# Expert rows kept in 128-row pages handed out during routing, tiles loaded from a page table two at a time, weight loads issued by ScalarE

**Trace summary.** The page is one execution under the profiler, slowest core; times in us unless marked ns, Lnnn a source line. Parts: engine busy times, 40 slices in busy tenths (PEclk is TensorE's granted clock), DMA queues, the critical chain, the costliest instruction groups (busy, mean ns, idle before and its releaser), DMA issues.

```text
span 2694.1 us, 64296 instructions
## 1 busy us (share of the span) xinstructions
PE 2336.0 (87%) x12196; PEld 1992.1 (74%) x12197; DVE 1462.0 (54%) x4712; ACT 1259.9 (47%) x2706; POOL 943.4 (35%) x1015
## 2 busy tenths in 40 slices
PE   7998899999899999919898988688987889988990
PEld 6886588888688888718887777577876778877880
DVE  4455567777677777635444444444443444445446
ACT  3344566566556666514344434344443434444443
POOL 1221025445354454542332333233332333323332
PEclk9999999999999999959999999799998999989995
DMA  3233113233332333356767767686767686777667
GB/s 118 94 113 90 63 57 132 106 119 114 137 128 107 119 113 112 117 204 143 170 148 174 150 139 174 184 186 119 155 141 172 147 185 119 155 182 165 133 128 277
DMA packets 173370, 376.49 MB, mean 140 GB/s; under 512 B 21088, under 2 KB 21088, under 8 KB 173152
## 3 DMA queue, kind: packets, MB, share of 16 engines
q0 software_dynamic: 62816, 148.93, 27.8%
q1 hardware_dynamic: 110464, 226.65, 26.6%
HBM read 182.68 MB, written 192.83 MB: 139 GB/s over the span
## 4 chain that ended last, share of the span: by engine, by line
DMA 19%; PE 14%; issue 10%; SPq 6%; DVE 3%; DVEq 3%; ACT 1%; ACTq 0%; another core or an unknown queue 0%; POOLq 0%; POOL 0%
DMA BIG<-sorted_rows 17%; PE bank L417 3%; PE bank L418 3%; PE bank L419 3%; PE bank L408 2%; DMA moe_sum<-X,aidx 2%; SPq L317 1%; DVEq L652 1%; SPq L342 1%; DVE WB L632 1%; SPq L306 1%; SPq L301 1%; PE bank L434 1%; SPq L307 1%; ACT BIG L544 1%
## 5 line engine op out<-in xcount | busy, mean ns | idle before, releaser
L1367 POOL DMA_INDIRECT moe_sum<-X,aidx x292 | 461.1, 1579 | 987.6 <-issue 571.6
L868 PE MATMUL bank<-WB,XH 128*128 128x512 f32 x1536 | 478.4, 393 | 0.0
L417 PE MATMUL bank<-WB,XL 128*128 x1168 | 435.0, 372 | 24.1 <-DVE XL L644 23.1
L418 PE MATMUL bank<-WB,XH 128*128 x1168 | 408.3, 350 | 0.0
L419 PE MATMUL bank<-WB,XH 128*128 x1168 | 407.9, 349 | 0.0
L868 PEld LDWEIGHTS bank<-WB,XH 128*128 128x128 f32 x1536 | 290.6, 189 | 60.0 <-issue 0.5
L408 PE MATMUL bank<-ident,BIG 128*128 128x128 f32 x1168 | 190.5, 287 | 161.7 <-DMA BIG<-sorted_rows 154.2
L868 PE MATMUL bank<-WB,XL 128*128 128x512 f32 x768 | 316.3, 412 | 10.8 <-DVE XL L1172 10.8
L868 PE MATMUL bank<-WB,SH 128*128 128x512 f32 x1024 | 318.9, 393 | 0.0
L408 PEld LDWEIGHTS bank<-ident,BIG 128*128 128x128 f32 x1168 | 134.4, 144 | 246.0 <-DMA BIG<-sorted_rows 214.1
L652 DVE SCALAR_TENSOR_TENSOR BIG<-BIG,bank x292 | 101.0, 346 | 391.8 <-ACT BIG L483 234.5
(11 more groups left out here) (179 smaller groups left out, 4425.1 us busy)
## 6 DMA issues: line engine op xcount, KB each, us to landing
BIG<-sorted_rows SPq DMA_DIRECT2D x293, 274.0 KB
sorted_rows<-BIG SPq DMA_DIRECT2D x65, 274.0 KB
X<-x_in SPq DMA_DIRECT2D x64, 256.0 KB, 2.8
RAW<-w_in SPq DMA_DIRECT2D x16, 768.0 KB
LATE<-w_in SPq DMA_DIRECT2D x16, 768.0 KB
moe_sum<-LATE SPq DMA_DIRECT2D x34, 256.0 KB, 3.0
LATE<-x_in SPq DMA_DIRECT2D x32, 256.0 KB
RAW<-wo_in SPq DMA_DIRECT2D x16, 512.0 KB, 3.5
```

What stands on the lines that cost most here:

```text
L417: nc.tensor.matmul(eu[s][:, 0:UP], XL[:, s, k, :], wh, start=k == 0, stop=False)
L418: nc.tensor.matmul(eu[s][:, 0:UP], XH[:, s, k, :], wh, start=False, stop=False)
L868: last = nc.tensor.matmul(ps, w, m, start=start and i == 0, stop=stop and i == len(terms) - 1)
L1367: nc.gpsimd.indirect_dma_start(acc_dram[:, :], bass.IndirectOffsetOnAxis(aidx[:, s:s + 1], 0), rows, None, compute_op=ALU.add).then_inc(s_ ...
```

**Starting point.**

- time, median of three: 2674.41 us
- profiled execution, its own time: 2695.88 us
- its span: 2694.1 us
- mean granted TensorE clock: 0.945
- TensorE matmuls, busy: 2336.0 us (87%)
- VectorE, busy: 1462.0 us (54%)
- ScalarE, busy: 1259.9 us (47%)
- GpSimd, busy: 943.4 us (35%)
- DMA of `sorted_rows` into SBUF in the chain that ended last: 17% of the span
- row loads, padding stores: 293, 65

**Computes.**

```python
x = x + layernorm(attention(layernorm(x)))        # linear attention, 16 heads
x = x + layernorm(moe(layernorm(x)))

def moe(x, wg, w1, v1, w2):                       # 32 experts, top 8, F = 192
    scores = softmax(x @ wg.T)
    weights, idx = top_k(scores, 8)
    weights = weights / sum(weights, -1)
    xs = x[tokens sorted by expert]               # 4096 * 8 = 32768 rows
    h = silu(ragged_dot(xs, w1)) * ragged_dot(xs, v1)
    return zeros.at[t_s].add(ragged_dot(h, w2) * w_s)
```

**Patch.** A row's place is now a page (128 rows) and an offset in it; an expert gets a new page when its last is full, counted over all 4096 tokens. The page numbers given out in each token tile are stored to DRAM, loaded back and turned, by compares and small products, into a table from tile number to DRAM row. SyncE loads tiles from that table, each of the two row buffers with a semaphore of its own. ScalarE issues the weight loads and splits the weights of e+2 after the last tile of expert e, as VectorE does. The cut diff:

```diff
-    sorted_dram = [nc.dram_tensor(f"sorted_rows{b}", (EXPERTS * CAP, ROW), f32, kind="Internal").ap() for b in range(BATCH)]
+    sorted_dram = nc.dram_tensor("sorted_rows", ((PAGES + 1) * PAGE, ROW), f32, kind="Internal").ap()
+    pages_dram = nc.dram_tensor("page_list", (TILES, EXPERTS, 2), f32, kind="Internal").ap()
...
+        def load_weights(eng, e, i):
+            to = raws[i]
+            eng.dma_start(to[:, 0:W13], w13_in[bass.ds(e, 1), :, :].rearrange("a p n -> p (a n)")).then_inc(s_ewr[i], 16)
+            eng.dma_start(to[:, W13:W13 + HID], w2_in[bass.ds(e, 1), 0:P, :].rearrange("a p n -> p (a n)")).then_inc(s_ewr[i], 16)
+            for h in range(2):
+                eng.dma_start(to[h * 64:(h + 1) * 64, W13 + HID:RAW_N],
+                              w2_in[bass.ds(e, 1), P:FFN, :].rearrange("a p n -> p (a n)")).then_inc(s_ewr[i], 16)
...
             def fill_pads(e, i):
...
+                row = sp.value_load(table[0:1, 2, bass.ds(e, 1)], min_val=0, max_val=PAGES * PAGE)
+                sp.dma_start(sorted_dram[bass.ds(row, P), :], padrow[:, 0, :]).then_inc(s_fill[i], 16)
+
-            def load_rows(g, src):
+            def load_rows(g, s):
+                row = sp.value_load(at_tile[0:1, 2, bass.ds(g + 2, 1)], min_val=0, max_val=PAGES * PAGE)
                 sp.wait_ge(s_T, g + 1)
                 sp.wait_ge(s_wr, g + 1)
-                sp.wait_ge(s_ld, 16 * g + 16)
                 stand(sp)
-                parity = g & 1
-                sp.dma_start(BIG[:, at(XR, parity, ROW, ROW)], src).then_inc(s_ld, 16)
+                sp.dma_start(xr[:, s, :], sorted_dram[bass.ds(row, P), :]).then_inc(s_ld[s], 16)
...
+            sp.wait_ge(s_pst, 16 * TILES)
+            for q in range(4):
+                sp.dma_start(listed[q * EXPERTS:(q + 1) * EXPERTS, :, :],
+                             pages_dram.rearrange("(k q) e j -> q e k j", q=4)[q]).then_inc(s_pld, 16)
...
-            def body(e, i, left):
-                n = [sp.value_load(table[0:1, b, bass.ds(e, 1)], min_val=1, max_val=HALF_TILES) for b in range(BATCH)]
-                first = sp.value_load(table[0:1, 3, bass.ds(e, 1)], min_val=0, max_val=MAX_TILES)
-                sp.wait_ge(s_fill[i], (e - i) * 16 + (32 if left > 1 else 48))
-                stand(sp)
-                with sp.Fori(0, n[0]) as t:
-                    load_rows(first + t, sorted_dram[0][bass.ds(e * CAP + t * P, P), :])
-                if left > 3:
-                    sp.wait_ge(s_elo, e + 2)
-                    stand(sp)
-                    load_weights(e + 3, 1 - i)
-                with sp.Fori(0, n[1]) as t:
-                    load_rows(first + n[0] + t, sorted_dram[1][bass.ds(e * CAP + t * P, P), :])
-                if left > 2:
-                    fill_pads(e + 2, i)
-                return first + n[0] + n[1]
-
-            with sp.Fori(0, XRING) as r:
-                body(2 * r, 0, EXPERTS)
-                load_x2(r, r)
-                body(2 * r + 1, 1, EXPERTS)
-            for e in range(2 * XRING, EXPERTS):
-                total = body(e, e % 2, EXPERTS - e)
-
-            load_rows(total, sorted_dram[0][0:P, :])
-            pairs = sp.value_load(pair_n[0:1, 0:1], min_val=EXPERTS, max_val=MAX_TILES // 2)
+            sp.wait_ge(s_fillx, 16)
+            sp.wait_ge(s_tiles, 1)
+
+            def pair(p, fill=False):
+                for s in range(2):
+                    g = 2 * p + s
+                    if fill:
+                        sp.wait_ge(s_fill[s], 16 * p + 16)
+                        stand(sp)
+                    load_rows(g, s)
+                    if fill:
+                        fill_pads(g + 2, s)
+
+            with sp.Fori(0, XRING) as p:
+                pair(p, True)
+                load_x2(p, p)
+            for p in range(XRING, EXPERTS // 2 - 1):
+                pair(p, True)
+            for s in range(2):
+                sp.wait_ge(s_fill[s], 16 * (EXPERTS // 2))
+            total = sp.value_load(pair_n[0:1, 0:1], min_val=TOKENS * TOP_K // P // 2, max_val=PAGES // 2)
+            with sp.Fori(EXPERTS // 2 - 1, total) as p:
+                pair(p)
+            load_rows(2 * total, 0)
...
+            steps = TILES // 4
+            pe.wait_ge(s_pld, 64)
+            for k in range(steps + 1):
+                pe.wait_ge(s_pcmp, k + 1)
+                pages_of = listed[:, k, 1:2] if k < steps else col[:, 3:4]
+                nc.tensor.matmul(bank[5][0:1, 0:MAX_TILES], pages_of, same[k % COMPARES], start=k == 0, stop=k == steps).then_inc(s_pmm, 1)
...
+            act.wait_ge(s_elo, 1)
+            load_weights(act, 2, 0)
...
             def body(e, q, first, n):
-                more = not (isinstance(e, int) and e + 2 >= EXPERTS)
-
-                def tile(g, split):
+                def tile(g):
                     same = g & 1
                     other = (g + 1) & 1
                     rows_high(g + 1, other)
-                    if split:
-                        weights_high(e + 2, (q + 2) % WSETS, q % 2, 0)
                     silu(g, same)
-                    if split:
-                        weights_high(e + 2, (q + 2) % WSETS, q % 2, 1)
                     act_high(g - 1, other)
-                    if split:
-                        weights_high(e + 2, (q + 2) % WSETS, q % 2, 2)
-                        weights_high(e + 2, (q + 2) % WSETS, q % 2, 3)
                     evacuate(g - 2, same)
-                    if split:
-                        weights_high(e + 2, (q + 2) % WSETS, q % 2, 4)
-                        weights_high(e + 2, (q + 2) % WSETS, q % 2, 5)
-
-                tile(first, more)
-                with act.Fori(1, n) as i:
-                    tile(first + i, False)
+
+                with act.Fori(0, n) as i:
+                    tile(first + i)
+                if not (isinstance(e, int) and e + 3 >= EXPERTS):
+                    act.wait_ge(s_elo, e + 2)
+                    stand(act)
+                    load_weights(act, e + 3, (q + 1) % 2)
+                if not (isinstance(e, int) and e + 2 >= EXPERTS):
+                    for piece in range(len(PIECES)):
+                        weights_high(e + 2, (q + 2) % WSETS, q % 2, piece)
...
+            for k in range(steps):
+                if k >= COMPARES:
+                    dve.wait_ge(s_pmm, k - COMPARES + 1)
+                nc.vector.tensor_scalar(same[k % COMPARES], iota_g[:, :], at_listed[:, k:k + 1], None, ALU.is_equal).then_inc(s_pcmp, 1)
...
-                wait(dve, s_rk, 2 * t)
-                nc.vector.tensor_tensor(rank[:, :], pr[:, 64:64 + EXPERTS], carry[:, :], ALU.add).then_inc(s_rk, 1)
-                dve.wait_ge(s_rk, 2 * t + 1)
-                nc.vector.tensor_tensor(carry[:, :], pr[:, 128:128 + EXPERTS], carry[:, :], ALU.add).then_inc(s_rk, 1)
+                wait(dve, s_pf, t)
+                wait(dve, s_used, t)
+                nc.vector.scalar_tensor_tensor(rank[:, :], pr[:, 64:64 + EXPERTS], 1.0 / PAGE, used[:, :], ALU.mult, ALU.add).then_inc(s_rk, 1)
...
+                dve.wait_ge(s_need, t + 1)
+                wait(dve, s_page, t)
+                wait(dve, s_notep, t - 1)
+                nc.vector.tensor_tensor_scan(page[:, s, :], need[:, :], need[:, :], page[:, 1 - s, EXPERTS - 1:EXPERTS], ALU.add, ALU.max
+                                             ).then_inc(s_page, 1)
+                dve.wait_ge(s_rk, 2 * t + 2)
+                nc.vector.scalar_tensor_tensor(used[:, :], need[:, :], -0.5, carry[:, :], ALU.mult, ALU.add).then_inc(s_used, 1)
...
+                nc.vector.scalar_tensor_tensor(spot[:, :], rank[:, :], 0.0, page[:, s, :], ALU.is_ge, ALU.mult).then_inc(s_spot, 1)
...
+                nc.vector.tensor_tensor(spot[:, :], spot[:, :], page0[:, :], ALU.max).then_inc(s_spot, 1)
...
+                nc.vector.tensor_tensor(rank[:, :], spot[:, :], rank[:, :], ALU.add).then_inc(s_spot, 1)
...
+            def last_pages(t):
+
+                dve.wait_ge(s_notep, t + 1)
+                dve.wait_ge(s_spot, 3 * t + 2)
+                nc.vector.scalar_tensor_tensor(page0[:, :], plist[:, :, 1], 0.5, page0[:, :], ALU.add, ALU.max).then_inc(s_pages, 1)
...
+            def pages_needed(t):
+
+                pool.wait_ge(s_rk, 2 * t + 2)
+                wait(pool, s_used, t)
+                wait(pool, s_plist, 2 * t)
+                wait(pool, s_notep, t)
+                stand(pool)
+                nc.gpsimd.tensor_scalar(need[:, :], carry[:, :], 0.0, None, ALU.is_gt).then_inc(s_need, 1)
+
+            def note_pages(t, s):
+
+                pool.wait_ge(s_page, t + 1)
+                wait(pool, s_pst, 16 * t)
+                wait(pool, s_pages, t)
+                nc.gpsimd.tensor_tensor(pages[:, :], pages[:, :], need[:, :], ALU.add).then_inc(s_plist, 1)
+                nc.gpsimd.tensor_tensor(plist[:, :, 1], page[:, s, :], need[:, :], ALU.mult).then_inc(s_notep, 1)
+                pool.wait_ge(s_plist, 2 * t + 1)
+                pool.wait_ge(s_notep, t + 1)
```

(160 more changed lines are left out.)

59 lines of the change are left out of this document (32 added, 27 removed).

**Outcome.** The edit saved 4.4% of the run time.

The changed kernel takes 2561.63 us (median of four, 2557.8 to 2563.91) against 2672.81 us (median of four, 2667.02 to 2683.19) for the kernel before on the same chip: 111 us less, a ratio of 0.9564 with a 95% interval of 0.9531 to 0.9598. Its profiled execution took 2557.8 us, with a span of 2556.1 us. The profiled execution of the kernel before took 2695.88 us, 23 us more than its median here, so of a difference between the two profiles (138.0 us of span) some 27 us are not the change's.

A forecast was written before the change was run, and what follows sets the result against it. The change was taken to act on the expert stage, 292 tiles at 4.83 us, mostly TensorE work plus row-load waits. Sum: 2674 - 97 (tiles) - 105 (net stalls) + 15 (costs) = 2487 us, given as 2480, range 2415 to 2565 us.

The forecast's parts named there:

- Fewer tiles: Expert stage: one region per expert instead of two halves the padding, about 272 tiles for 292; twenty at 4.83 us, 97 us less.
- Stalls for row loads: Expert stage: with two loads in flight and weights on another queue, 135 of TensorE's 201 us of row-load waits go.
- What comes back by the splits: Expert stage: splitting an expert's weights in one go holds VectorE 3.27 us, costing perhaps 1 us per expert, 30 us.
- New costs: Pass B's extra VectorE operations and GpSimd round trip add about 5 us, the page list before the first row load about 10.
- The way to the other side: Pass B stalls 4 us in each of 32 token tiles, expert tiles stay at 4.83 us; near 2715 us, slower 0.03.

**Why the prediction was right in its direction and too fast by 80 us.**

The prediction was 2480 us with a range of 2415 to 2565 us; measured were 2561.63 us, inside the range by 3 us. That it lies inside is luck, as one term was too small by 70 us. Its sum was 97 us for twenty tiles fewer, 105 us net for stalls, less 15 us of new costs. It took these terms from a profiled execution of 2695.88 us and subtracted them from a median of 2674.41 us. The two profiled executions differ by 138 us of span, the medians by 111 us, so some 27 us of what is read below as the difference of two traces is not the change's.

**The main cause of the measured outcome.** The kernel gained 111 us because it runs 18 tiles fewer (274 instead of 292, 75 us of matmul time at 4.18 us each) and because TensorE hardly waits for row loads any more (152.1 to 3.6 us); and it gained no more than that because the weight splits, now one clump at the end of each expert with ScalarE's issue of the weight loads in front, make TensorE wait for the low part of the next tile (23.1 to 120.5 us) and cost some 100 to 105 us. That last figure is an estimate from a measured one: with the splits put back between the steps of an expert's first tile, and the weight loads issued behind that tile, the kernel took 2483.3 us, and 2608.3 us with the clump, both with a minimum of two tiles for each expert and so 280 tiles. These 125 us belong to 30 pauses of TensorE longer than 2 us; the changed kernel has 24, since the second of two clumps with a single tile between them makes no such pause.

**Fewer tiles: right.** 272 tiles were estimated from full tiles plus half a tile for each expert; there are 274. The term of 97 us came to 75 us of busy time, or 87 us at the whole 4.83 us a tile then took. No run changed the number of tiles alone in the kernel before.

**Stalls for row loads: right in direction, wrong in part on the reason.** The prediction took 201 us, the wait of TensorE's weight loads, and expected 135 us of it to go. The matmuls themselves waited 152.1 us in the stage, and 148.5 us of it went. That the 135 us come near this is luck: the base was too large, and the share that went, two thirds, too small. Also, it named two causes, one load in flight and weight loads ahead in the same queue. Moving the weight loads alone to ScalarE in the kernel before gained 30 us (0.7 to 1.6%) and left 123.6 us of waits. Allowing only one row load in flight in the changed kernel cost 14 us, and 21 us where the clump was taken out too. A third cause was not in the prediction: SyncE's own serial work at each expert, register loads and padding stores, some 7 us between two row loads. With the padding stores moved off SyncE too, the waits fell to 87.4 us and the time by a further 22 us. The rest of that work was not taken out alone. One load in flight probably still has a part, beside that work: with the weight loads moved, row loads followed one another every 4.13 us from 1364 to 1418 us of the trace, where a tile takes TensorE 3.98 us when nothing holds it up, so that a delay was not made up there. How the 152.1 us divide between the causes stays open, as two loads in flight were not tried in the kernel before. And part of the waits is only hidden by the clump, in whose pauses the loads can catch up: without the clump the changed kernel, with 280 tiles, waits 47.7 us for rows.

**What comes back by the splits: the step that failed.** The prediction allowed 1 us for each of about 30 experts, 30 us, on the argument that VectorE's burst of 3.27 us is less than a tile's 3.98 us. It came to 125 us for 30 experts, 4.2 us for each, where every expert has two tiles, and to some 100 to 105 us in the changed kernel; of the 82 us by which the prediction was too fast, 70 to 75 us lie here. Three things were left out. VectorE's burst does not begin when VectorE is free: it waits 2.32 us for ScalarE, which first issues four DMAs for 2.1 us; with the issue put behind the splits the kernel took 2512.5 us, 49 us less. A clump delays both engines that stand between a tile's transposes and its products, so it falls on TensorE nearly whole. And a pause of 4.54 us is followed by matmuls at a granted clock of 0.50, the 1.2 GHz level, each starting 0.32 us after the last and not 0.17 us; over the stage the same matmuls were busy 44.9 us longer, at a mean granted clock of 0.94 and not 1.00, out of the 127.5 us between the two kernels with and without the clump. On this the Trainium skill, "TensorE: Matmul & The Clock Gate", section "What's actually happening", says that a gate before the array passes only part of the 2.4 GHz pulses, depending on how busy the array is; the granted clock of 0.50 behind the pause agrees.

**New costs: right that they are small.** 15 us were allowed for routing and the page list; the stage began 3.0 us later than before. The way to the other side, the round trip to GpSimd stalling pass B by 4 us in each token tile, did not happen. Nor did the accumulating DMAs hold a tile at 4.83 us: it took 4.63 us, and 4.26 us with the splits in the first tile (1188.1 / 279).

**What to carry to other kernels.**

Work of two engines that a third depends on should be laid between the steps of a tile, not in one clump behind it, and DMAs should be issued behind the work that others wait for: with 280 tiles that is 125 us, more than the 111 us that the whole change brought. When a wait for a load is to be taken away, look not only at the load's queue and its depth but at what its issuing engine does between two issues. And take the matmuls' own wait, not the weight loads', as what a stall costs.

**What the runs showed of the hardware that was not expected.**

- A row load that runs beside weight loads is slow in either case. In the kernel before, one issued at 1341.05 us right behind four weight loads in the same queue took 7.87 us; with the weight loads on ScalarE's queue one still took 7.23 us, and the kernel gained only 30 us of 2677 us. The Trainium skill, "DMA: Bandwidth & Descriptors", section "Issuing engines are not separate DMA queues", says that DMAs started by any engine run on the same 16 DMA engines and that several issuers save only issue time. The trace agrees as far as one place can: with the weights on ScalarE's queue, which issued four of their loads between 1344.84 and 1347.80 us, the chain of waits has the 7.23 us for the row load that starts at 1345.82 us, beside 2.8 to 4.6 us for the others between 1300 and 1420 us.
- ScalarE's DMA issue instructions held it up for 2.1 us where they stood ahead of its splits, and ran beneath them where they stood behind: an issue of 0.35 us at 1515.90 us, during a split of 0.52 us that began at 1515.77 us. This was worth 49 us over the kernel.
- The pauses cost twice. With 31 waits for XL of up to 6.7 us the stage ran at a granted clock of 0.94; with the splits in the first tile, where waits for XL are 1.0 us at most and those for row loads 5.5 us at most, it ran at 1.00, and the same 280 tiles took 44.9 us less matmul time.
